# A two-layer graph attention kernel: its software pipeline ordered anew on all engines, layer norms issued in pieces, value bias as 32-row matmuls

## What was changed

- Each engine's list of pieces in `steps` has a new order, and so have the DMA queue's issues. TensorE now works on pairs `n - 1` to `n - 6` in step `n`, ScalarE and VectorE on `n` to `n - 5`, GpSimd on `n` to `n - 6`. Every engine runs 71 steps instead of 69.
- `PE_BANKS` has the same 34 jobs, in TensorE's new order and on other banks.
- On TensorE feed-forward moves from the start of a step to between the transposes of L0's and L1's attention output. The two L1 attention products now run back to back. In L1's scores the mask matmuls are issued ahead of the wait for q and k.
- Layer norms: adding the residual, statistics, aggregation and normalising become pieces of their own on VectorE. On GpSimd scale and shift become separate pieces, as do the last scaling and the last addition. Reciprocals and maxima are issued singly too.
- The value bias was a 128-row matmul of ones with `bv_rows` (rows 0 and 32 filled). It is now a 32-row matmul at row group `i` for value block `i`, and is issued before the wait for the transposed x. `bv_rows` is filled at the start by eight DMAs of one row each, within SBUF.
- The DMA queue loads pair `m + 2` of x just behind the second transpose of pair `m`'s L0 probabilities; before it loaded pair `m + 1` behind the first.

```diff
+DEPTH = 7
...
-    ("f", 2, 3, "f_added", 1, 1),
-    ("v1", 1, 4, "v1_lo", 1, 1),
-    ("y0", 7, 2, "y0_added", 1, 1),
-    ("v0_1", 2, 1, "v0_lo", 4, 2),
-    ("oT0", 3, 1, "oT0_lo", 1, 1),
-    ("oT1", 5, 4, "oT1_affine", 1, 1),
+    ("oT0", 3, 2, "oT0_lo", 1, 1),
+    ("f", 7, 3, "f_added", 1, 1),
+    ("oT1", 3, 5, "oT1_affine", 1, 1),
+    ("y0", 6, 2, "y0_added", 1, 1),
+    ("v0_1", 0, 1, "v0_lo", 4, 2),
+    ("v1", 3, 4, "v1_lo", 1, 1),
...
-        bv_rows = sb("bv_rows", [V], F16)
+        bv_rows = sb("bv_rows", [BANK], F16)
...
+                sp.wait_ge(s_lo, 2)
+                for i in range(ROWS):
+                    cols = slice(i % 2 * BANK, (i % 2 + 1) * BANK)
+                    sp.dma_start(bv_rows[i * DH:i * DH + 1, :], bv_hi[0:1, cols]).then_inc(s_bias, 16)
+                    sp.dma_start(bv_rows[i * DH + 1:i * DH + 2, :], bv_lo[0:1, cols]).then_inc(s_bias, 16)
+                sp.wait_ge(s_bias, 2 * 16 * ROWS)
...
                 def steps(n):
-                    if live(n - 1):
-                        transpose_probs_0(n - 1, 0)
-                    if live(n):
-                        load_x(n)
-                        load_adj0(n)
-                    if live(n - 1):
-                        transpose_probs_0(n - 1, 1)
-                    if live(n - 4):
-                        transpose_probs_1(n - 4, 0)
-                        transpose_probs_1(n - 4, 1)
-                    if live(n - 5):
-                        store(n - 5)
-                    if live(n - 2):
-                        load_adj1(n - 2)
-
-                pipeline(steps, 0, 5)
+                    if live(n - 3):
+                        transpose_probs_0(n - 3, 1)
+                    if live(n - 6):
+                        transpose_probs_1(n - 6, 0)
+                    if live(n - 2):
+                        load_adj0(n - 2)
+                    if live(n - 1):
+                        load_x(n - 1)
+                    if live(n - 6):
+                        transpose_probs_1(n - 6, 1)
+                    if live(n - 7):
+                        store(n - 7)
+                    if live(n - 4):
+                        load_adj1(n - 4)
+                    if live(n - 2):
+                        transpose_probs_0(n - 2, 0)
+
+                pipeline(steps)
...
+                def value_biases_0(m, jobs):
+                    for i in jobs:
+                        bank_free(f"v0_{i}", m)
+                    for i in jobs:
+                        rows = slice(i * DH, (i + 1) * DH)
+                        nc.tensor.matmul(ps(f"v0_{i}")[:], ones16[rows, :], bv_rows[rows, :], start=True, stop=False,
+                                         tile_position=(i * DH, 0))
+
                 def values_0(m, i):
                     g, cols = i // 2, slice(i % 2 * BANK, (i % 2 + 1) * BANK)
-                    bank_free(f"v0_{i}", m)
-                    pe.wait_ge(S["xT0_lo"], m + 1)
-
-                    nc.tensor.matmul(ps(f"v0_{i}")[:], ones16[:], bv_rows[:, cols], start=True, stop=False)
+                    x_transposed(m)
                     products(ps(f"v0_{i}")[:], rows_of(wv0, xT0, g, cols), first=False).then_inc(S["v0_ps"], 1)
...
+                def scores_1(m):
+                    for r in range(ROWS):
+                        bank_free(f"s1_{r}", m)
+                    pe.wait_ge(S["adj1_mask"], m + 1)
+                    for r in range(ROWS):
+                        nc.tensor.matmul(ps(f"s1_{r}")[:], ident16[:], neg_mask[:].unsqueeze(2).broadcast_to([P, G, C, P]),
+                                         start=True, stop=False)
+                    pe.wait_ge(S["q1_sb"], m + 1)
+                    pe.wait_ge(S["k1_sb"], m + 1)
+                    heads_scores(1, q1, k1, False).then_inc(S["s1_ps"], 1)
...
                 def steps(n):
+                    if live(n - 2):
+                        value_biases_0(n - 2, (2,))
+                        values_0(n - 2, 2)
+                    if live(n - 6):
+                        last_product(n - 6)
+                    if live(n - 4):
+                        transpose_x2(n - 4)
+                    if live(n - 2):
+                        value_biases_0(n - 2, (3,))
+                        values_0(n - 2, 3)
+                    if live(n - 1):
+                        transpose_x(n - 1)
+                    if live(n - 2):
+                        transpose_edges(n - 2)
+                    if live(n - 3):
+                        transpose_x1(n - 3)
+                    if live(n - 4):
+                        queries_keys_1(n - 4, "k1", wk1)
+                        queries_keys_1(n - 4, "q1", wq1)
+                    if live(n - 3):
+                        hidden(n - 3, 0)
+                        hidden(n - 3, 1)
+                        hidden(n - 3, 2)
+                        hidden(n - 3, 3)
+                    if live(n - 4):
+                        scores_1(n - 4)
+                    if live(n - 1):
+                        queries_keys_0(n - 1, "q0", wq0)
+                    if live(n - 2):
+                        attend_0(n - 2, 0)
+                    if live(n - 1):
+                        queries_keys_0(n - 1, "k0", wk0)
+                    if live(n - 2):
+                        attend_0(n - 2, 1)
+                    if live(n - 5):
+                        attend_1(n - 5, 0)
+                        attend_1(n - 5, 1)
+                    if live(n - 1):
+                        scores_0(n - 1)
+                        value_biases_0(n - 1, (0,))
+                        values_0(n - 1, 0)
+                    if live(n - 2):
+                        transpose_attention_0(n - 2)
                     if live(n - 3):
                         feed_forward(n - 3)
+                    if live(n - 5):
+                        transpose_attention_1(n - 5)
+                    if live(n - 2):
+                        output_projection(n - 2)
+                    if live(n - 1):
+                        value_biases_0(n - 1, (1,))
+                        values_0(n - 1, 1)
                     if live(n - 4):
                         values_1(n - 4)
-                    if live(n - 2):
-                        output_projection(n - 2)
-                    if live(n - 1):
-                        values_0(n - 1, 1)
-                        values_0(n - 1, 2)
-                    if live(n - 5):
-                        last_product(n - 5)
-                    if live(n - 3):
-                        transpose_x2(n - 3)
-                    if live(n - 1):
-                        values_0(n - 1, 3)
-                    if live(n - 3):
-                        queries_keys_1(n - 3, "k1", wk1)
-                    if live(n - 2):
-                        transpose_x1(n - 2)
-                    if live(n - 1):
-                        transpose_edges(n - 1)
-                    if live(n - 3):
-                        queries_keys_1(n - 3, "q1", wq1)
-                    if live(n - 2):
-                        hidden(n - 2, 0)
-                        hidden(n - 2, 1)
-                        hidden(n - 2, 2)
-                        hidden(n - 2, 3)
-                    if live(n):
-                        transpose_x(n)
-                    if live(n - 1):
-                        attend_0(n - 1, 0)
-                    if live(n - 3):
-                        scores(1, q1, k1, n - 3)
-                    if live(n - 4):
-                        attend_1(n - 4)
-                    if live(n - 1):
-                        attend_0(n - 1, 1)
-                    if live(n):
-                        queries_keys_0(n, "q0", wq0)
-                        queries_keys_0(n, "k0", wk0)
-                        values_0(n, 0)
-                        scores(0, q0, k0, n)
-                    if live(n - 1):
-                        transpose_attention_0(n - 1)
-                    if live(n - 4):
-                        transpose_attention_1(n - 4)
-
-                pipeline(steps, 0, 5)
+
+                pipeline(steps)
...
-                def statistics(name, rows, m):
-
-                    st, mv, _, _ = ln[name]
+                def rows_in(name, g):
+
+                    return ps("w")[:, g * D:(g + 1) * D] if name == "w" else {"y0": y0, "f": f, "o1": o1}[name][:, g]
+
+                def statistics(name, m):
+
+                    st = ln[name][0]
+                    made, per = {"y0": ("y0_added", 1), "f": ("f_added", 1), "o1": ("o1_scaled", 2), "w": ("w_ps", 1)}[name]
+                    dve.wait_ge(S[made], per * m + per)
+                    for g in range(G):
+                        V_.bn_stats(st[:, g], rows_in(name, g)).then_inc(S[name + "_stats"], 1)
+
+                def aggregate(name, m):
+
+                    st, mv = ln[name][0:2]
                     if past(m):
                         dve.wait_ge(S[name + "_normed"], m if name == "w" else 2 * m)
-                    for g in range(G):
```

(107 more changed lines are left out.)

362 lines of the change are left out of this document (185 added, 177 removed).

## The program it belongs to

```python
x = L0(x, adj); x = L1(x, adj)              # x 128 graphs x 128 nodes x 256, adj 128x128 per graph
# L0, 8 heads of 32, 4 edge types
q, k = src @ Wq + bq, src @ Wk + bk
attn = softmax(einsum('bhid,bhjd->bhij', q, k) / sqrt(dh))
for r in range(4):
    v_r = src @ Wv[r] + bv[r]
    out = out + einsum('bhij,bhjd->bhid', attn * (adj == r), v_r)
x = layernorm(src + out @ Wo + bo, g1, beta1)
return layernorm(x + gelu(x @ W1 + b1) @ W2 + b2, g2, beta2)      # W1 256 x 1024
# L1, 8 heads of 32
e = leaky_relu(einsum('whqd,whkd->whqk', x @ Wq, x @ Wk), 0.2)
attn = softmax(where(adj > 0, e, -9e15))
out = layernorm(attn @ (x @ Wv), g1, b1)
return layernorm(concatenate([out, x]) @ Wffn.T, g2, b2) + x
```

## The kernel as it stood

| | |
|---|---|
| time, median of 3 runs | 2665.45 us (2662.31 to 2666.25) |
| span of the profiled execution | 2664.5 us |
| TensorE, matmul | 2484.1 us busy (93%), 31496 matmuls |
| TensorE, weight load | 1991.9 us (75%) |
| ScalarE | 2271.1 us (85%) |
| VectorE | 2100.7 us (79%) |
| GpSimd | 1914.5 us (72%) |
| chain that ended last, by engine | PE 42%, POOL 16%, ACT 16%, issue 11%, DVE 10%, DMA 2% |

### Profiler output for the unedited kernel

The page is one execution under the profiler, slowest core; times in us unless marked ns, Lnnn a source line. Parts: engine busy times, 40 slices in busy tenths (PEclk is TensorE's granted clock), DMA queues, the critical chain, the costliest instruction groups (busy, mean ns, idle before and its releaser), DMA issues.

```text
span 2664.5 us, 83008 instructions
## 1 busy us (share of the span) xinstructions
PE 2484.1 (93%) x31496; PEld 1991.9 (75%) x31496; DVE 2100.7 (79%) x3730; ACT 2271.1 (85%) x6226; POOL 1914.5 (72%) x2126
## 2 busy tenths in 40 slices
PE   2799999999999999999999999999999999999974
PEld 1577777778777777777777877877777777777763
DVE  4578888888888878878888888888888888787842
ACT  3588998998898888898899899889989988888963
POOL 1358778777777867777877777787777777677764
PEclk9899999999999999999999999999999999999986
DMA  4134424424433433433442443343344334244222
GB/s 130 33 57 89 75 59 89 83 60 80 89 68 66 89 68 66 89 68 66 89 83 56 84 89 65 69 89 74 60 89 83 65 75 83 54 86 83 57 55 44
DMA packets 610377, 196.72 MB, mean 74 GB/s; under 512 B 539072, under 2 KB 609216, under 8 KB 609984
## 3 DMA queue, kind: packets, MB, share of 16 engines
q1 hardware_dynamic: 606816, 188.01, 36.5%
q10 hardware_dynamic: 3168, 3.41, 0.5%
HBM read 40.38 MB, written 16.78 MB: 21 GB/s over the span
## 4 chain that ended last, share of the span: by engine, by line
PE 42%; POOL 16%; ACT 16%; issue 11%; DVE 10%; DMA 2%; POOLq 0%; ACTq 0%; SPq 0%; DVEq 0%
PE bank L432 28%; PE bank L516 7%; ACT bank L699 4%; ACT p L688 3%; POOL x L1160 2%; ACT L688 2%; PE bank L449 2%; POOL x L1162 2%; PE bank L497 2%; DMA out_dram<-x2b 2%; ACT oT_f L792 2%; PE bank L490 2%; ACT k L708 2%; POOL y_rs L1123 2%; POOL p1h L1166 1%
## 5 line engine op out<-in xcount | busy, mean ns | idle before, releaser
L931 DVE TENSOR_TENSOR pm<-pT,bank 128x4096 f16<-128x4096 f16 x256 | 567.6, 2278 | 2.5 <-DMA pT<-p0h 2.5
L432 PE MATMUL bank<-wv,xT 128*128 128x512 f16 (+1 forms) x2304 | 471.0, 345 | 6.0 <-DVE p0h L886 1.9
L432 PEld LDWEIGHTS bank<-wv,xT 128*128 128x128 f16 x2304 | 222.7, 98 | 189.1 <-DVE p0h L886 18.3
L432 PE MATMUL bank<-w,h 128*128 128x256 f16 x3072 | 355.3, 277 | 0.0
L432 PE MATMUL bank<-yT,w 128*128 128x256 f16 x3072 | 346.1, 273 | 6.3 <-DVE yT L886 0.8
L699 ACT ACTIVATE bank<-bank,p_nmax 128x128 f32<-128x128 f32 x1024 | 347.3, 340 | 1.3 <-DVE p_nmax L915 1.3
L432 PEld LDWEIGHTS bank<-yT,w 128*128 128x128 f16 x3072 | 296.5, 98 | 54.5 <-DVE yT L886 20.4
L432 PEld LDWEIGHTS bank<-w,h 128*128 128x128 f16 x3072 | 305.4, 99 | 39.1
L688 ACT ACTIVATE p<-p,p_nmax 128x128 f32<-128x128 f32 x1024 | 326.3, 397 | 4.3 <-DVE p_nmax L901 3.6
L1151 POOL TENSOR_TENSOR h<-h_f,h 128x512 f16<-128x512 f32 x256 | 297.5, 1174 | 5.5 <-ACT h L675 5.5
L1166 POOL TENSOR_TENSOR p1h<-p,p1h 128x512 f16<-128x512 f32 x256 | 291.2, 1159 | 6.5 <-ACT p1h L729 6.5
(11 more groups left out here) (127 smaller groups left out, 5632.7 us busy)
## 6 DMA issues: line engine op xcount, KB each, us to landing
x_sb<-in_x_dram SPq DMA_DIRECT2D x64, 256.0 KB, 3.5
adj_i<-in_adj_dram SPq DMA_DIRECT2D x128, 128.0 KB, 3.1
out_dram<-x2b SPq DMA_DIRECT2D x64, 256.0 KB, 2.1
pT<-p0h SPq DMA_TRANSPOSE x128, 4.7
pT<-p1h SPq DMA_TRANSPOSE x128, 4.8
pm<-in_L_gnn_W_dram ACTq DMA_DIRECT2D x1, 1024.0 KB, 13.1
pm<-in_L_gnn_W_dram SPq DMA_DIRECT2D x1, 1024.0 KB, 16.5
h_f<-in_L_gnn_Wffn_dram SPq DMA_DIRECT2D x1, 512.0 KB, 10.5
```

The lines of the kernel that those rows point to most:

```text
L432: last = nc.tensor.matmul(o, l, r, start=(first and k == 0), stop=(k == len(todo) - 1))
L931: V_.tensor_tensor(pm0[g][:, s], pT0[g][:, s].unsqueeze(1).broadcast_to([P, REL, HEADS, P]), edges[:, g].unsqueeze(2).broadcast_to([P, REL ...
```

## Forecast, written ahead of the run

TensorE was taken to bound the steady part, busy 976.7 of 1000 us. From 2665 us, 32 us of steady idle time and 2 us at the ends came off, giving 2631 us, range 2600 to 2672.

## Timing with the edit

The edit saved 1.8% of the run time.

The kernel after takes 2616.16 us (median; 2615.18 to 2618.54) against 2665.85 us before (the median with a fourth run; 2665.45 us is that of three): 0.9819 of the time, 95% interval 0.9805 to 0.9832, or 49.7 us less. The profiled execution has a span of 2616.7 us (before 2664.5 us).

A forecast was written before the change was run, and what follows sets the result against it.

The forecast's parts named there:

- of 54 us of idle time in the steady part 32 go: TensorE's steady part, 220 to 2540 us: idle 23.3 us in 1000, 54 us in all; 0.6 of it taken off, 32 us.
- Feed-forward between the two attention transposes covers the second wait: TensorE: 5.4 us of feed-forward, waiting for nothing, covers the second transpose's 0.69 us wait for VectorE's normalising in one step.
- Smaller pieces on VectorE let an urgent one go first: VectorE's and GpSimd's smaller pieces let an urgent one go first; no size of its own within the 32 us.
- The bias costs nothing for having 32 rows: TensorE's value bias matmul: still 512 columns, 0.38 us pipelined with its neighbours; 0 us expected from its 32 rows.
- The ends change by -2 us, give or take 10: Start and end of the kernel: no added work in two added steps, a pair's chain stays, x comes earlier; -2 us.
- The strongest way to a slower kernel, the new banks tie TensorE to ScalarE: TensorE's banks: 1 us wait for ScalarE in 64 steps, 0.5 us of old waits left, 2697 us; slower had 0.16.

## Afterwards

### Why the prediction was right, and where it was lucky

Forecast were 2631 us (2600 to 2672) and a gain of 34 us; measured were 2616.2 us and 49.7 us. **The main cause of the gain is that two hold-ups of TensorE, the limit before and after, are gone: GpSimd's wait for the store of the output, which made some steps long, and the late x at the start.** The forecast's sum had the first as a nameless part of an average and the second in a term of 2 us.

The 59 steady steps are 25.3 us shorter (2323.8 to 2298.5 us). In the old kernel, with one GpSimd piece moved behind the work that TensorE needs and nothing else changed, they were already 22.2 us shorter, and the kernel took 2648.0 us, 14.5 us less. In the new kernel GpSimd's wait for the store is 0.3 us in all, where it was 26.8 us. That the wait would cost as much in the new order was not tested, since no run put it back there. The first four steps are 18.4 us shorter; with late loads of x for the first four pairs alone they were 14.2 us longer again, and the new kernel took 2632.0 us, 15.8 us more. The end gave 4.8 us, and the set-up cost 0.7: 25.3 + 18.4 + 4.8 - 0.7 = 47.8 us, the difference of the two profiled spans.

Point by point:

- **TensorE is the limit, and of 54 us of idle time in the steady part 32 go: right in number, by luck.** The traces show 59.8 us and a fall of 33.6 us, against 8.3 us more busy time. But with the 128-row bias put back in the new kernel, the steady part took 2291.7 us, 32.1 us less than before, and its idle time was 54.8 us, only 5.0 less. So 28.6 of the 33.6 us are waits that the dearer bias matmuls filled. Such a fall wins nothing: this kernel was the faster one, at 2609.6 us.
- **Feed-forward between the two attention transposes covers the second wait: right in the trace, wrong as a cause.** The wait did go. In the old kernel it was 22.6 us in the 59 steps, so 0.4 us a step; the 0.69 us that the forecast read stood in one of the long steps. It also went when only the GpSimd piece was moved: then 0.60 us of waiting stood behind the feed-forward, and the usual step was 38.99 us (before 39.02). With the feed-forward alone moved (and what reads the second transpose) the time rose to 2689.7 us, by 27 us: the feed-forward then waited for GpSimd's low part of h, 0.20 us in a usual step, and L1's keys 0.83 us for the low part of x2, L1's input.
- **Smaller pieces on VectorE let an urgent one go first: right.** With VectorE's pieces put back into runs in the new kernel the time was 2768.7 us. The interleaved order is worth more than the whole change gained, in the order that is built on it.
- **The uneven steps were not seen.** Before, ten of 59 steady intervals, from one transpose of x to the next, were 39.9 to 42.4 us where the median is 39.02. GpSimd waited for the store of the output, the scaling behind it came late, TensorE waited up to 1.9 us, and in some of these steps the lower clock then held for a while. All 59 steps exceed the median by 21.6 us in sum; with the one GpSimd piece moved, by 1.2 us. The one step whose rows the forecast used is a long one too, 40.25 us.
- **The bias costs nothing for having 32 rows: wrong, though small.** In the new kernel TensorE's row of matmuls is 0.58 us longer in each step than with the 128-row bias: from a bias matmul to the next one it is 0.32 us in place of 0.21, and three of the four also start 0.1 us later. In the steady part that is 35.4 us of busy time. With the 128-row bias put back the new kernel took 2609.6 us, 6.6 us less, and not the 37 us that 64 x 0.58 us would give: the rest turned into waiting for a bank, 0.82 us a step in place of 0.40. The Trainium skill, page TensorEngine Tiling (Array Packing), section Key Properties, says that changing the tiling mode drains TensorE; by that rule single 32-row matmuls between 128-row ones pay for the switch. The trace agrees: 0.32 against 0.21 us, and the bias matmul that follows the 32-row matmuls of the scores starts 0.1 us sooner with 32 rows, the other three 0.1 us later.
- **The ends change by -2 us, give or take 10: the term that was mis-sized.** They gave 22.5 us (18.4 + 4.8 - 0.7). Most of it is the start, where x is loaded earlier: 15.8 us by the run with late loads. In the old order x of the second pair at the very start gave nothing (2665.8 against 2666.3 us): the fifth pair still came at 178.4 us. Why the earlier load pays in the new order was not tested.
- **The strongest way to a slower kernel, the new banks tie TensorE to ScalarE: the right kind, another bank.** The transpose of x2 waited 0.40 us in every step for VectorE's third low part of the probabilities, whose bank it was given. On the bank of the second part the kernel took 2594.8 us, 21.4 us less. The forecast's price of 32 us does not come out of its terms: 1 us and 0.5 us of waiting in 64 steps are 96 us, against 54 us before, so 42 us more.

The forecast lay 15 us too high, mostly because the ends were mis-sized by 20 us, and the busy time by 8 us the other way. Its direction and its range held, its reason for the steady part did not.

What stays open: why the store landed late in 17 steps and not in the others; which orders of the single engines brought the usual step from 39.02 to 38.79 us, since the parts are not additive; why TensorE's busy time with the old bias is 27.1 us under that of the old kernel, of which 5.9 us are feed-forward matmuls that ran slower there (324.7 against 318.8 us); and the price of feed-forward's old place in the new kernel. Moving it back without the banks gave 3092.9 us, because both transposes share a bank, and says nothing on the old order.

### What to carry to other kernels

In a pipeline of in-order engines the orders, the banks and the places in the DMA queue are one design: of eight single moves of a piece or a load tried here, one helped (14.5 us), one did nothing, and six cost 16 to 570 us. Look for the wait that occurs in every step and ask what frees the bank or buffer in question; a line of the bank table was worth 21 us, while 0.58 us of work taken off the limiting engine in each step was worth 6.6 us in all. A fall in idle time is no gain where the work grew to fill it, and a wait that goes may come back a few matmuls later: read the step time too. Both edits, the bank and the bias, together gave 2588.8 us, 1.0% below the changed kernel. And look at the spread of the steps beside their mean: a few long ones pointed to a single piece in the wrong place.

### What the runs showed of the hardware beyond what was expected

A short stop of TensorE cost more than itself. In the long step of before, with 1.71 and 0.69 us of waiting close together, the granted clock fell to 0.57 in the next 4 us and the following 48 matmuls took 7.07 us in place of 5.40. From 1000 to 2000 us the rows round the granted clock to 1.00 before as after, so it takes windows of a few us to see this. In the run with a wait of about 5 us in each step, where both transposes stood ahead of the feed-forward and shared a bank, the granted clock was 0.94 over these 1000 us.

VectorE's normalising (TENSOR_SCALAR) took twice as long in the order in which GpSimd is at work beside it. Before, the pieces of y and f ran while GpSimd waited for their results:

```profile
L979 DVE TENSOR_SCALAR o<-o,o_mv,o_rs 128x256 f32<-128x256 f32 x128 | 140.4, 1136 | 47.4 <-POOL o_rs L1123 47.2
L979 DVE TENSOR_SCALAR y<-y,y_mv,y_rs 128x256 f32<-128x256 f32 x128 | 47.1, 410 | 8.4 <-POOL y_rs L1123 4.6
L979 DVE TENSOR_SCALAR f<-f,f_mv,f_rs 128x256 f32<-128x256 f32 x128 | 47.1, 410 | 44.3 <-POOL f_rs L1123 44.3
```

After, GpSimd has other pieces in between (one of 1.27 us starts at 1324.59 us, the normalising of y at 1324.66), and all three are slow:

```profile
L1044 DVE TENSOR_SCALAR y<-y,y_mv,y_rs 128x256 f32<-128x256 f32 x128 | 106.1, 868 | 13.8 <-POOL y_rs L1204 13.8
L1044 DVE TENSOR_SCALAR o<-o,o_mv,o_rs 128x256 f32<-128x256 f32 x128 | 100.7, 826 | 14.4 <-POOL o_rs L1204 12.5
L1044 DVE TENSOR_SCALAR f<-f,f_mv,f_rs 128x256 f32<-128x256 f32 x128 | 98.0, 805 | 25.8 <-POOL f_rs L1204 25.7
```

The busy times (the first number behind the bar) sum to 234.6 us before and 304.8 us after, 70.2 of the 70.8 us that VectorE's busy time rose. It cost nothing that the total shows, and that GpSimd is its cause was not tested. The Trainium skill, page GPSIMD Engine Reference, section Specifications, lists GpSimd's SBUF interfaces as shared with VectorE; the rows fit that and do not prove it.
